# Second feed forward of a macaron block: adding scatters into four sums per token in place of eight slots per token

## The edit

Each token gets four sums in HBM (`y_sums`) in place of eight slots. The sums are cleared during attention, by a DMA from a tile of zeros. Tile c adds its rows into sum c modulo 4 of their tokens, with `compute_op=ALU.add` in the indirect DMA; rows that are not the tile's own go to 128 x 4 lost rows behind the sums. Before scatter c GpSimd waits until scatter c-4, the earlier one into the same sum, has landed. There are eight semaphores for landed scatters in place of four. The placed row carries one number of the token (four times the token) in place of eight keys and eight destinations, and shrinks from 208 to 196 values. The index of a group of four tiles is two operations of VectorE in place of five. At the end 0.5 MB for each batch is loaded in place of 1 MB, and four rows for each token are added in place of eight.

```diff
-SHORT_ROW, ROW = 192, 208
-W_COL, KEY_COL, DEST_COL = D, D + E, D + E + TOP_K
+SHORT_ROW, ROW = 192, 196
+W_COL, TOKEN_COL = D, D + E
+SUMS = 4
...
         if self.long_rows:
-            nc.vector.tensor_scalar(self.xr[:, at, :, DEST_COL:DEST_COL + TOP_K], self.dest0[:, :, :], float(r * SEQ * TOP_K), None, ALU.add)
+            nc.vector.tensor_scalar(self.xr[:, at, :, TOKEN_COL], self.dest0[:, :], float(r * SEQ * SUMS), None, ALU.add)
...
     def take_y(self, act, q):
         act.wait_ge(self.y_done, q + 1)
         if q >= YP:
-            act.wait_ge(self.sent[q % YP], self.per_pair * (q // YP))
+            for signal, count in self.freed(q - YP):
+                act.wait_ge(signal, count)
...
-        y_rows = nc.dram_tensor("y_rows", [DUMMY + TOKENS * TOP_K, D], FP32).ap()
+        y_sums = nc.dram_tensor("y_sums", [(TOKENS + P) * SUMS, D], FP32).ap()
...
-            parts = sb("parts", [P, BATCH, 2 * TOP_K, D], FP32, parts_scope)
+            parts = sb("parts", [P, BATCH, 2 * SUMS, D], FP32, parts_scope)
...
+                own = (TOKENS + P) * SUMS // P
+                sp.dma_start(y_sums.rearrange("(p n) d -> p n d", n=own), zeros[:, 0:D].unsqueeze(1).broadcast_to([P, own, D])).then_inc(sums_cleared, 16)
...
+            summed = [sem(f"summed{n}_") for n in range(2 * YP)]
+
+            def freed(q):
+                return [(summed[c % (2 * YP)], 16 * (c // (2 * YP) + 1)) for c in (2 * q, 2 * q + 1)]
...
+                pool.wait_ge(sums_cleared, 16)
                 for c in range(SLOT_TILES):
-                    pool.wait_ge(index_ready, c // IDX_GROUP + 1)
-                    pool.wait_ge(expert.y_ready, c // 2 + 1)
+                    if c % IDX_GROUP == 0:
+                        pool.wait_ge(index_ready, c // IDX_GROUP + 1)
+                    if c % 2 == 0:
+                        pool.wait_ge(expert.y_ready, c // 2 + 1)
+                    if c >= SUMS:
+                        before = c - SUMS
+                        pool.wait_ge(summed[before % (2 * YP)], 16 * (before // (2 * YP) + 1))
                     nc.gpsimd.indirect_dma_start(
-                        out=y_rows, out_offset=bass.IndirectOffsetOnAxis(ap=e_index[:, c // IDX_GROUP % IDX_SLOTS, c % IDX_GROUP:c % IDX_GROUP + 1], axis=0),
-                        in_=ys[:, c // 2 % YP, c % 2, :], in_offset=None).then_inc(expert.sent[c // 2 % YP], 16)
+                        out=y_sums, out_offset=bass.IndirectOffsetOnAxis(ap=e_index[:, c // IDX_GROUP % IDX_SLOTS, c % IDX_GROUP:c % IDX_GROUP + 1], axis=0),
+                        in_=ys[:, c // 2 % YP, c % 2, :], in_offset=None, compute_op=ALU.add).then_inc(summed[c % (2 * YP)], 16)
...
-                    for k in range(TOP_K):
+                    for k in range(SUMS):
                         last = nc.tensor.matmul(sum_ps[n % 2].rearrange("p (s d) -> p s d", s=2), ident[:, :], rows[:, :, k, :],
-                                                start=(k == 0), stop=(k == TOP_K - 1))
+                                                start=(k == 0), stop=(k == SUMS - 1))
...
-                        for q in (2 * (g - IDX_SLOTS), 2 * (g - IDX_SLOTS) + 1):
-                            dve.wait_ge(expert.sent[q % YP], 32 * (q // YP + 1))
-                    for c in range(first, first + IDX_GROUP):
-                        n = c - first
-                        nc.vector.scalar_tensor_tensor(out=e_match[:, n, :], in0=xg[:, c % XG, KEY_COL:KEY_COL + TOP_K], scalar=key_of[:, c:c + 1],
-                                                       in1=xg[:, c % XG, DEST_COL:DEST_COL + TOP_K], op0=ALU.is_equal, op1=ALU.mult,
-                                                       accum_out=e_dest[:, n:n + 1]).then_inc(matched, 1)
-                    dve.wait_ge(matched, IDX_GROUP * (g + 1))
-                    nc.vector.tensor_tensor(e_index[:, g % IDX_SLOTS, :], e_dest[:, :], dummy_row[:, first:first + IDX_GROUP],
-                                            ALU.add).then_inc(index_ready, 1)
+                        for c in range((g - IDX_SLOTS) * IDX_GROUP, (g - IDX_SLOTS + 1) * IDX_GROUP):
+                            dve.wait_ge(summed[c % (2 * YP)], 16 * (c // (2 * YP) + 1))
+                    here = slice(first, first + IDX_GROUP)
+                    rows = slice(first % XG, first % XG + IDX_GROUP)
+                    nc.vector.tensor_tensor(e_dest[:, :], xg[:, rows, TOKEN_COL], good[:, here], ALU.mult).then_inc(matched, 1)
+                    dve.wait_ge(matched, g + 1)
+                    nc.vector.tensor_tensor(e_index[:, g % IDX_SLOTS, :], e_dest[:, :], other_row[:, here], ALU.add).then_inc(index_ready, 1)
```

More of the change, by code:

```diff
@@ L39 @@
 SLOT_TILES = 320
-DUMMY = SLOT_TILES * P
 XG, YP, IDX_GROUP, IDX_SLOTS = 20, 4, 4, 4
@@ L161, in slots @@
         dve.wait_ge(self.chain, r * self.CHAIN + 4)
-        keys = self.xr[:, at, :, KEY_COL:KEY_COL + TOP_K] if self.long_rows else self.keys
         for s in range(2):
-            last = nc.vector.max(keys[:, s, :], slot[:, s, :])
+            last = nc.vector.max(self.keys[:, s, :], slot[:, s, :])
         last.then_inc(self.chain, 1)
         dve.wait_ge(self.chain, r * self.CHAIN + 5)
-        nc.vector.tensor_scalar(self.index[:, r, :, :], keys[:, :, :], -1.0, None, ALU.add).then_inc(self.index_ready, 1)
+        nc.vector.tensor_scalar(self.index[:, r, :, :], self.keys[:, :, :], -1.0, None, ALU.add).then_inc(self.index_ready, 1)
         if self.long_rows:
-            nc.vector.tensor_scalar(self.xr[:, at, :, DEST_COL:DEST_COL + TOP_K], self.dest0[:, :, :], float(r * SEQ * TOP_K), None, ALU.add)
+            nc.vector.tensor_scalar(self.xr[:, at, :, TOKEN_COL], self.dest0[:, :], float(r * SEQ * SUMS), None, ALU.add)
     def weigh(self, dve, r):
@@ L204, in __init__ @@
         (self.c, self.cT, self.ci, self.ni, self.n, self.start, self.end, self.expert, self.tile, self.other, self.slot,
-         self.hot, self.t_expert, self.t_start, self.t_count, self.nth, self.left, self.first, self.strict, self.ident) = scratch
+         self.hot, self.t_expert, self.t_start, self.t_count, self.nth, self.left, self.first, self.turn, self.lost, self.strict, self.ident) = scratch
         self.base, self.weight, self.column = tables[:3]
-        self.key, self.dummy = tables[3:] if match else (None, None)
+        self.good, self.other_row = tables[3:] if match else (None, None)
         self.by_row = None if match else tables[3]
@@ L292, in on_dve @@
         nc.vector.tensor_copy(self.base[:, :], a(self.left))
-        nc.vector.tensor_scalar(self.key[:, :], a(self.left), self.slot[:, 0:1], 1.0, ALU.add, ALU.add)
         step(nc.vector.tensor_scalar(a(self.first), a(self.first), self.slot[:, 0:1], None, ALU.add))
@@ L296, in on_dve, with __init__ @@
         step(nc.vector.scalar_tensor_tensor(out=a(self.nth), in0=a(self.nth), scalar=float(P), in1=a(self.first), op0=ALU.mult, op1=ALU.is_le))
[L297 to L301, removed]
+        step(nc.vector.tensor_tensor(self.good[:, :], a(self.nth), a(self.t_count), ALU.mult))
+        step(nc.vector.tensor_scalar(a(self.first), self.good[:, :], 0.5, self.lost[:, 0:1], ALU.is_lt, ALU.mult))
+        nc.vector.tensor_tensor(self.other_row[:, :], a(self.first), a(self.turn), ALU.add).then_inc(self.ready, 1)
 class Expert:
-    def __init__(self, nc, sem, tag, bank, buffers, tables, per_pair):
-        self.nc, self.tables, self.per_pair = nc, tables, per_pair
+    def __init__(self, nc, sem, tag, bank, buffers, tables, freed=None):
+        self.nc, self.tables = nc, tables
         self.xg, self.xT, self.silu_s, self.h_s, self.hT, self.ys, self.expert_s, self.ident = buffers
@@ L314, in __init__ @@
         self.sent = [s(f"sent{n}_") for n in range(YP)]
+        self.freed = freed or (lambda q: [(self.sent[q % YP], 16 * (q // YP + 1))])
         self.x_turned, self.xT_taken, self.gu_done, self.silu_done = s("x_turned"), s("xT_taken"), s("gu_done"), s("silu_done")
@@ L488, in macaron_block @@
         index_y = mb("index_y", [P, BATCH, 2, TOP_K], I32)
-        dest0 = mb("dest0", [P, 2, TOP_K])
+        dest0 = mb("dest0", [P, 2])
         shared = (xs, xr, mb("r_stats", [P, TILES, 6]), mb("r_mean_var", [P, TILES, 2]), mb("r_var_eps", [P, TILES]), mb("r_rstd", [P, TILES]), neg_half,
@@ L505, in list_buffers @@
                        buf("l_other", [P, tiles]), buf("l_slot", [P, 1])]
-            scratch += [buf(f"l_{name}", [P, tiles]) for name in ("hot", "t_expert", "t_start", "t_count", "nth", "left", "first")]
-            return (*scratch, strict, ident)
+            scratch += [buf(f"l_{name}", [P, tiles]) for name in ("hot", "t_expert", "t_start", "t_count", "nth", "left", "first", "turn")]
+            return (*scratch, buf("l_lost", [P, 1]), strict, ident)
         def tile_buffers(buf):
@@ L522, in macaron_block @@
             z_cnt_i = fb("cnt_i", [P, 4, E], I32)
-            z_dest_i = fb("dest_i", [P, 2 * TOP_K], I32)
+            z_dest_i = fb("dest_i", [P, 2], I32)
```

(46 more changed lines are left out.)

## The computation

```python
x = x + 0.5 * ffn(layernorm(x))      # first feed forward
x = x + attention(layernorm(x))      # 16 heads of 64, 256 tokens in each batch
x = x + 0.5 * ffn(layernorm(x))      # second feed forward

def ffn(h):                           # 4096 tokens (16 x 256) of 128 values, float32
    probs = softmax(h @ gate_w.T)     # 64 experts
    top_w, top_i = top_k(probs, 8)
    cw = weights of the 8 experts, over their sum, zero elsewhere
    for e in range(64):               # hidden size 96
        out += (silu(h @ wg[e]) * (h @ wu[e])) @ wd[e] * cw[:, e, None]
```

## Where the time went without the edit

| | us |
|---|---|
| median of three runs | 1758.98 |
| lowest, highest | 1752.64, 1760.26 |
| profiled execution: its own time | 1761.77 |
| profiled execution: span | 1760.0 |
| busy in the span: TensorE matmul | 1401.5 (80%) |
| VectorE | 1033.7 (59%) |
| ScalarE | 1046.5 (59%) |
| GpSimd | 1112.5 (63%) |

### Profiler output for the unedited kernel

One profiled execution on the slowest core, in us unless ns is written; L12 is line 12 of the kernel. 1 busy time (PEld: TensorE's weight loads), 2 busy tenths in 40 slices (PEclk: granted clock), 3 DMA queues, 4 the chain that ended last, 5 costly groups with the idle time before them and its releaser, 6 DMA issues.

```text
span 1760.0 us, 38548 instructions
## 1 busy us (share of the span) xinstructions
PE 1401.5 (80%) x9699; PEld 1131.0 (64%) x9699; DVE 1033.7 (59%) x4280; ACT 1046.5 (59%) x3169; POOL 1112.5 (63%) x1171
## 2 busy tenths in 40 slices
PE   1248989898997999999999999999467777777737
PEld 0137878887886666676666766677256666666635
DVE  4325545553443788888988898888533333333325
ACT  0028857775765777777777777777235544455520
POOL 5766735677770527676767676643657777777750
PEclk9999989998998999999999999999679999899969
DMA  9967867787886602121212121111154444444438
GB/s 376 386 211 224 245 186 217 232 245 200 227 226 178 207 19 64 57 66 59 64 59 66 57 64 59 52 40 40 62 153 136 139 134 137 134 138 139 131 112 358
DMA packets 255858, 259.59 MB, mean 147 GB/s; under 512 B 34080, under 2 KB 230816, under 8 KB 253088
## 3 DMA queue, kind: packets, MB, share of 16 engines
q1 hardware_dynamic: 212496, 166.86, 31.7%
q0 software_dynamic: 43008, 90.25, 15.6%
q10 hardware_dynamic: 144, 0.03, 0.0%
HBM read 126.45 MB, written 130.55 MB: 146 GB/s over the span
## 4 chain that ended last, share of the span: by engine, by line
PE 24%; DVE 16%; issue 10%; POOL 9%; DMA 6%; ACT 2%; SPq 1%; DVEq 0%; POOLq 0%; ACTq 0%
POOL y_rows L1324 7%; PE bank L778 5%; PE bank L766 4%; PE bank L788 4%; DMA y_rows<-ys,e_index 4%; PE bank L799 4%; DVE neg_max L974 4%; DVE prob L984 3%; PE bank L759 2%; DMA parts<-y_rows 2%; PE bank L808 2%; POOL placed_rows L195 2%; PE bank L368 1%; DVE rows_of L574 1%; DVE ctxT L992 1%
## 5 line engine op out<-in xcount | busy, mean ns | idle before, releaser
L1324 POOL DMA_INDIRECT y_rows<-ys,e_index x320 | 310.0, 969 | 112.5 <-issue 77.7
L195 POOL DMA_INDIRECT placed_group<-xr,index x256 | 246.7, 964 | 142.0 <-issue 77.0
L195 POOL DMA_INDIRECT placed_rows<-xr,index x256 | 259.7, 1015 | 117.6 <-issue 73.7
L387 DVE SCALAR_TENSOR_TENSOR z_e_h<-bank,z_xg,z_e_silu 128x96 f32<-128x96 f32 x448 | 121.3, 312 | 248.8 <-ACT z_e_silu L379 233.7
L883 ACT ACTIVATE prob<-bank,neg_max 128x256 f32<-128x256 f32 x512 | 237.0, 472 | 31.0 <-DVE neg_max L974 29.9
L368 PE MATMUL bank<-expert_s,z_e_xT 128*128 x896 | 197.0, 344 | 14.7 <-ACT z_e_xT L359 7.5
L974 DVE TENSOR_REDUCE neg_max<-bank 128x2 f32<-128x512 f32 x256 | 174.4, 682 | 27.1 <-PE bank L778 27.0
L706 POOL DMA_INDIRECT rows_of<-y_group,index_y x160 | 153.8, 962 | 46.9 <-issue 46.0
L984 DVE TENSOR_SCALAR prob<-prob,row_inv 128x256 f32<-128x256 f32 x512 | 168.2, 370 | 9.0
L891 ACT ACTIVATE probT<-bank 128x512 f32<-128x512 f32 x256 | 153.4, 599 | 31.3 <-PE bank L788 16.0
L788 PE MATMUL bank<-ident,prob 128*128 128x128 f32 x1024 | 163.6, 283 | 5.7 <-DVE prob L984 1.4
(11 more groups left out here) (238 smaller groups left out, 3214.9 us busy)
## 6 DMA issues: line engine op xcount, KB each, us to landing
z_xg<-placed_group SPq DMA_DIRECT2D x448, 96.0 KB
xg<-placed_rows SPq DMA_DIRECT2D x320, 104.0 KB
y_group<-z_ys SPq DMA_DIRECT2D x224, 128.0 KB
placed_group<-zeros SPq DMA_DIRECT2D x3, 6144.0 KB, 19.8
parts<-y_rows SPq DMA_DIRECT2D x16, 1024.0 KB, 20.6
expert_s<-in_expert_w SPq DMA_DIRECT2D x4, 2560.0 KB
placed_rows<-zeros SPq DMA_DIRECT2D x1, 6656.0 KB
y_rows<-ys,e_index POOLq DMA_INDIRECT x320
```

The lines of the kernel that those rows point to most:

```text
L195: self.nc.gpsimd.indirect_dma_start(out=table, out_offset=bass.IndirectOffsetOnAxis(ap=self.index[:, r, s, k:k + 1], axis=0), in_=self.xr[ ...
L387: last = self.nc.vector.scalar_tensor_tensor(out=self.h_s[:, q % 2, n, :], in0=self.gate_of(q)[:, n, F:GU], scalar=self.xg[:, (2 * q + n) ...
L1324: nc.gpsimd.indirect_dma_start(out=y_rows, out_offset=bass.IndirectOffsetOnAxis(ap=e_index[:, c // IDX_GROUP % IDX_SLOTS, c % IDX_GROUP:c ...
```

## Expected

The prediction took GpSimd's 320 scatters in the second feed forward, one every 1.27 us, to bound the kernel. It summed 1759 - 22 (tail) + 6 (stalls) = 1743 us, range 1733 to 1815.

## Measured

New time over old: 1.0945, so slower.

The changed kernel takes 1924.19 us, median of four runs (1918.92 to 1925.79), against 1758.78 us for the kernel before: ratio 1.0945, 95% interval 1.0924 to 1.0965. It is 165 us slower; the profiled execution has a span of 1924.0 us against 1760.0.

What follows compares the result with a forecast made beforehand.

Steps and rivals of the forecast that it cites:

- the pace of the scatters: Second feed forward: GpSimd starts 320 scatters, one every 1.27 us, and this pace stays nearly whole after the change.
- The issue of an adding scatter: Second feed forward, on GpSimd: each scatter busy 0.97 us with 0.30 us of issue behind it, kept for adding ones.
- a second way to the other side: Second feed forward: a longer issue on GpSimd for an adding descriptor would also make the kernel slower; slower overall had 0.38.
- a longer landing: Second feed forward: read and write in sequence, landing about 6 us, pace 1.5 us, 74 us more, end about 1811 us.
- The new wait: Second feed forward: scatter c waits until c-4 has landed; four starts are 5.1 us, about 6 us of stalls.
- The landing: Second feed forward: plain scatters land 2.7 us after their start, adding ones in 3.5 to 4.5 us, some past 5.1.
- The tail: After the last scatters, about 54 us: halving 16 MB of parts saves about 19 us, fewer products about 3, together 22.
- The clearing during attention: In attention: writing 8.65 MB of zeros counts as nothing, as most of the DMA is idle; 6.1 MB took 19.8 us.
- VectorE's shorter index work: Second feed forward: the shorter index work on VectorE is off the path, so no gain is counted.

## Review

### Why the prediction was wrong

The prediction was 1743 us, a gain of 16; the kernel takes 1924.19 us, a loss of 165. The step that failed is the pace of the scatters: it kept 0.97 us for the issue of each, and an adding one takes 1.554 us, which makes the stage 187 us longer.

- **The issue of an adding scatter, taken as unchanged at 0.97 us: the miss, and the main cause.** The second feed forward goes at the pace at which GpSimd issues 320 scatters, one after the other. An adding one takes it 1.554 us instead of 0.969, with the same gap of 0.30 us behind it: 320 x 0.585 = 187 us. The eight-slot kernel whose scatters were made to add, with nothing else changed but a clearing of the slots during attention, took 1945.92 us against 1754.89, and its issues 1.553 us; the changed kernel with plain scatters (the adding left out, all else kept) took 1733.62 us, and its issues 0.969. Earlier scatters in flight do not cause it, as the first adding scatter of all already takes 1.60 us. The prediction named a longer issue as a second way to the other side, but priced only a longer landing, at 1811 us; the measured time lies 113 us beyond that. It had no row of an adding DMA, and kept the duration of a plain one for the very instruction whose duration was the bound of the stage.
- **The new wait, each scatter for the landing of the fourth before it, with about 6 us of stalls: nothing.** The gap before a scatter is 0.30 us throughout, also where the trace names a landing as the last thing before it, in the changed kernel (23 gaps, 7.0 us) and with plain scatters at 1.27 us each (91 gaps, 27.7 us). An adding scatter lands 3.3 us after the start of its issue (median; 4.9 the longest of 318), where 3.5 to 4.5 with some past 5.1 was estimated. Four starts of the changed kernel are 7.4 us, so the fourth before had landed at least 2.6 us ahead for each of these. With plain scatters, four starts are 5.1 us and the longest landing is 4.7 us: the margin shrank to 0.4 us and still held.
- **The landing, estimated as a plain one with part of a read trip added: right in kind, but most of the delay is the issue.** The times at which the 16 counts of a scatter's semaphore are complete give, for the changed kernel, a median of 3.34 us (318 scatters), and with its scatters made plain 2.38 us (286 scatters). Of the 0.96 us between them 0.585 is the longer issue, and about 0.4 us lies behind it. That can be the reading of the destination or the larger number of packets (144 in place of 32), which no run separates. The last scatter of each kernel, the kernel before and then the changed one, shows the same (start, us to landing):

```profile
1704.78 2.24 DMA y_rows<-ys,e_index
...
1890.04 3.36 DMA y_sums<-ys,e_index
```

  Without the issue that is 1.27 and 1.81 us. The 2.7 us that the prediction took for a plain landing came from the chain of waits, whose landings are mostly later than the 2.38 us that is the median of all plain ones in the changed kernel.
- **The tail, 22 us less: right.** From the last scatter's start to the end it went from 55.2 to 34.0 us, 21.2 less; with plain scatters the whole kernel gained 21 us. Two parts of 0.5 MB come in about 2.5 us, two of 1 MB took 4.9. From the first load to the last batch's products it is 19.9 us less (19 forecast), and from there to the end 2.5 less (3 forecast); the later landing of the last scatter takes 1.1 us back, which the sum did not have.
- **The clearing during attention, counted as nothing: right as far as can be seen.** 8.65 MB landed in 54.9 us while attention ran, and the first scatter started at 1296.7 us, before at 1298.5. By the row it was compared with (6144 KB in 19.8 us, that is 6.3 MB and not 6.1) it would have been 27 us; twice that was still hidden.
- **VectorE's shorter index work, counted as nothing: right.** VectorE's busy time for each scatter issued from 1300 to 1500 us fell from 0.47 us (74.14 us for 158 issues) to 0.34 us (36.98 us for 109), and from 1320 to 1850 us it stood waiting for scatters to free the buffers of the indices for 402 us.

What the longer issue consists of is only partly known. Halving the rows of each scatter left 0.495 of the 0.585 us, so most of the price is paid once for each instruction. The Trainium skill, "Perfetto Trace Analysis", section "DMA Instruction — SWDGE (GPSIMD)", says that the recorded end of such an instruction is the end of descriptor generation on GpSimd (descriptors are the entries that tell a DMA engine what to move) and not of the movement. The traces agree that it is not the end of the movement: the record ends after 1.55 us and the rows land 3.3 us after the start. That the longer issue is the making of descriptors is what the page would make of it; no run here shows it. The Trainium skill, "Collectives: The Full Stack", section "Part 3: Why 7× under link rate — side-by-side accounting", says of ReduceScatter that its reduction takes two read descriptors for each chunk instead of one. A price of more descriptors alone would be expected to follow the rows; the measured one does so only in its smaller part, 0.0014 us more for each row, 0.18 of 0.585 us. The packets do follow the rows (144 for an adding scatter of 128 rows, 80 for one of 64), so they do not account for the rest either. That rest, about 0.4 us by the line through two points, is not explained by any run here.

### What to carry to other kernels

When a stage is paced by the issue of one instruction, any option set on that instruction is first a question about its issue time, before its landing or its bytes: a gain of 21 us in a tail does not pay for 0.585 us in each of 320 issues. Here the count of scatters stayed at 320. As an estimate from the two paces, 1.27 and 1.86 us, adding scatters would have to do the work in about two thirds as many instructions to keep the stage as short; otherwise they fit where GpSimd has idle time. If no row of the trace has the new form of the instruction, its issue time is unknown and the range must allow for a longer one. The cheapest way to learn it is the old kernel with the option alone: here that one edit showed the whole loss, 191 us.

### What the runs showed of the hardware

- An adding scatter costs the DMA engines much more as well. The queue of GpSimd's DMAs and its issues, from 1400 to 1600 us (packets, MB, share of 16 engines; then the scatters issued), first in the changed kernel with plain scatters, then in the changed kernel:

```profile
q0 software_dynamic: 5007, 10.25, 14.6%
...
y_sums<-ys,e_index POOLq DMA_INDIRECT x157
```

```profile
q0 software_dynamic: 15539, 7.08, 37.5%
...
y_sums<-ys,e_index POOLq DMA_INDIRECT x109, 3.3
```

  Each plain scatter takes 5007 / 157 = 32 packets and 0.146 x 16 x 200 / 157 = 3.0 us of engine time; an adding one takes 143 packets and 0.375 x 16 x 200 / 109 = 11.0 us, for the same 64 KB. The sizes of the packets in the two traces say why there are more: a plain scatter is 16 packets of 4096 bytes and 16 of 4 bytes, an adding one 128 of 512 bytes, one for each row, and 16 of 4 bytes, 144 in all. With 64 rows it is 32 packets plain and 80 adding. It isn't the bound here: all queues together hold the engines to about 60%.
- TensorE's granted clock fell although TensorE was no bound. Engines' busy time from 1300 to 1500 us in the kernel before, then in the changed kernel (PE, PEld, DVE, ACT, POOL; then granted clock, DMA share, GB/s):

```profile
1300.00:1500.00 200.00, 144.91 (x950) 127.95 (x950) 74.14 (x518) 100.80 (x316) 152.15 (x158) 0.94 0.49 141
...
1300.00:1500.00 200.00, 136.91 (x657) 118.57 (x655) 36.98 (x162) 69.89 (x220) 167.07 (x109) 0.75 0.60 95
```

  The mean is 0.75 of full speed, a mix of the levels of 2.4 and 1.2 GHz, against 0.94 in the same stretch before; TensorE did 657 matmuls there, before 950. Its matmuls with gate and up rose from 355 to 413 ns (means over the stage), with no effect on the time that the trace shows, since from 1320 to 1850 us GpSimd never waited for their results.
